# Query attention: the causal mask of the key-major scores applied to the probabilities by VectorE, in place of a product with the identity on TensorE

**Profiler page.** The page is one execution under the profiler, slowest core; times in us unless marked ns, Lnnn a source line. Parts: engine busy times, 40 slices in busy tenths (PEclk is TensorE's granted clock), DMA queues, the critical chain, the costliest instruction groups (busy, mean ns, idle before and its releaser), DMA issues. The chain is left out here.

```text
span 2764.0 us, 33703 instructions
## 1 busy us (share of the span) xinstructions
PE 2310.9 (84%) x12546; PEld 1605.2 (58%) x12546; DVE 1297.5 (47%) x2316; ACT 877.4 (32%) x1693; POOL 627.2 (23%) x770
## 2 busy tenths in 40 slices
PE   4999979778776788699888966999888996699995
PEld 3444448446554466599866744555545665566664
DVE  4777633466653565775351233454424554322222
ACT  1455545332231422533143422333224222122221
POOL 4111020432333234331113742000013000122222
PEclk9999989788887689799978976999978996699998
DMA  3000000300000403000031330000000004411113
GB/s 81 1 1 2 1 31 1 29 1 1 1 1 1 125 3 99 9 1 1 1 120 33 102 103 5 1 1 1 1 12 26 1 1 162 149 35 33 33 29 110
DMA packets 48988, 93.08 MB, mean 34 GB/s; under 512 B 17938, under 2 KB 33310, under 8 KB 47040
## 3 DMA queue, kind: packets, MB, share of 16 engines
q1 hardware_dynamic: 30120, 55.52, 6.2%
q0 software_dynamic: 15456, 26.42, 4.0%
q10 hardware_dynamic: 3256, 9.00, 1.1%
HBM read 68.13 MB, written 22.78 MB: 33 GB/s over the span
## 5 line engine op out<-in xcount | busy, mean ns | idle before, releaser
L656 PE MATMUL m_ps<-m_w,m_xt 128*128 (+1 forms) x744 | 295.0, 538 | 0.3 <-issue 0.3
L1013 DVE TENSOR_TENSOR m_hid<-m_act_g,m_ps 128x229 f32<-128x229 f32 (+1 forms) x168 | 64.6, 384 | 366.6 <-ACT m_act_g L826 366.6
L656 PEld LDWEIGHTS m_ps<-m_w,m_xt 128*128 128x128 f32 (+1 forms) x744 | 135.3, 193 | 102.2 <-issue 87.1
L690 PE MATMUL m_ps<-m_w,m_ht 114*128 (+2 forms) x744 | 179.0, 381 | 2.1 <-ACT m_y L847 1.5
L3091 DVE TENSOR_REDUCE ta_mx<-ta_ps_s 128x2 f32<-128x1024 f32 x128 | 150.7, 1219 | 50.3 <-PE ta_ps_s L2934 50.2
L1811 PE MATMUL sb_ps<-sb_uh,s_abc 128*128 128x276 f32 x768 | 152.6, 295 | 5.9 <-POOL sb_ul L1917 5.9
L763 POOL DMA_INDIRECT s_y<-m_y,m_slot x84 | 83.0, 989 | 292.9 <-ACT m_y L847 292.9
L3049 ACT ACTIVATE ta_pt<-ta_ps_s 128x1024 f32<-128x1024 f32 x128 | 124.6, 1023 | 67.7 <-PE ta_ps_s L2950 66.9
L690 PEld LDWEIGHTS m_ps<-m_w,m_ht 114*128 114x128 f32 (+2 forms) x744 | 133.0, 190 | 18.4 <-issue 3.4
L1811 PEld LDWEIGHTS sb_ps<-sb_uh,s_abc 128*128 128x128 f32 x768 | 124.4, 192 | 7.2 <-POOL sb_ul L1917 3.9
L826 ACT ACTIVATE m_act_g<-m_ps 128x229 f32<-128x229 f32 (+2 forms) x186 | 65.4, 352 | 195.3 <-PE m_ps L656 195.3
(11 more groups left out here) (761 smaller groups left out, 5202.3 us busy)
## 6 DMA issues: line engine op xcount, KB each, us to landing
m_w<-in_m_w SPq DMA_DIRECT2D x8, 2144.0 KB, 9.1
m_w<-in_m_w SPq DMA_DIRECT2D x1, 5120.0 KB, 20.0
f_w<-in_f_w SPq DMA_DIRECT2D x27, 128.0 KB
tx_w<-in_L_txt_w SPq DMA_DIRECT2D x2, 1024.0 KB, 5.9
s_rows<-f_rows SPq DMA_DIRECT2D x2, 1008.0 KB
s_extra<-f_zero SPq DMA_DIRECT2D x1, 2016.0 KB
s_rows<-m_rows ACTq DMA_DIRECT2D x6, 336.0 KB
s_rows<-g_xn ACTq DMA_DIRECT2D x6, 336.0 KB
```

What stands on the lines that cost most here:

```text
L656: mm = nc.tensor.matmul(ps[0:n, u_bank(q, c), 0:2 * (f1 - f0)], xt[q % 2][:, k, 0:n], both[:, :, k, f0:f1], start=(k == 0), stop=(k == KD ...
L690: mm = nc.tensor.matmul(ps[0:n, Y_BANK, 0:D], ht[q % 2][0:FT[f], f, 0:n], of[0:FT[f], f * D:(f + 1) * D], start=(f == 0), stop=(f == NF - 1))
L1013: v.tensor_tensor(hid[q % 2][:, f0:f1], act_g[q % len(act_g)][:, f0:f1], ps[:, u_bank(q, c), f1 - f0:2 * (f1 - f0)], ALU.mult).then_inc(hi ...
```

**Timings so far.**

- time, median of 3 runs: 2762.54 us (2761.4 to 2765.12)
- the profiled execution: 2765.85 us, span 2764.0 us, mean granted TensorE clock 0.883
- query attention in the trace: from about 1687 us to about 2020 us of the span
- busy over the whole span: PE 2310.9 us (84%), PEld 1605.2 (58%), DVE 1297.5 (47%), ACT 877.4 (32%), POOL 627.2 (23%)
- DVE row maxima (L2647), 64: 56.4 us, mean 882 ns
- ACT exponentials (L2597), 64: 58.6 us, mean 915 ns

**Computes.**

```python
k = x @ Wk                                   # x: (4, 549, 256), one head of 32 for keys and values
v = x @ Wv
q = jnp.einsum('btc,qcd->bqtd', x, Wq)       # 8 query heads of 32
wei = jnp.einsum('bqtd,bsd->bqts', q, k) * scale
causal = jnp.tril(jnp.ones((t, t), dtype=bool))
wei = jnp.where(causal, wei, -jnp.inf)
wei = jax.nn.softmax(wei, axis=-1)
out = jnp.einsum('bqts,bsd->btqd', wei, v)
out = out.reshape(b, t, -1)
return out @ Wp + bp
```

**Change tried.** The two matmuls with the identity behind the scores by key are gone. In their place VectorE takes, after the exponential, the minimum of the diagonal block of the probabilities with a table `cap` of 0 (masked) and 1e30 (kept), in place. The table is made once at the start of the stage from `mask_k`. The product with the values waits for VectorE instead of ScalarE in units 1 to 3 of a step. Unit 3 has two diagonal blocks. The masks of the scores by query and of the image rows stay as they are.

```diff
+        cap = sc.sb("cap", [P, P])
@@
+        masked_done = sc.sem("masked_done")
@@ scores_by_key
                         c = 0 if t < 3 else 2 * P
-                        by_key(o[:, :, c:c + T - t * P], b, I + t * P, I + (t + 1) * P, s, t * P, False)
-                        mm = masked(o[:, :, c:c + P], w.mask_k)
+                        mm = by_key(o[:, :, c:c + T - t * P], b, I + t * P, I + (t + 1) * P, s, t * P, True)
@@ with_values
-                pe.wait_ge(act_took, by_act["P", m])
+                if j == 0:
+                    pe.wait_ge(act_took, by_act["P", m])
+                else:
+                    pe.wait_ge(masked_done, (NTL - 1) * s + j)
@@ VectorE
             chain = Chain(dve, own)
+            chain.step(nc.vector.tensor_scalar(cap[:], w.mask_k[:].bitcast(F32), 0.0, BIG, ALU.is_ge, ALU.mult))
@@
+            def mask_probabilities(i):
+                dve.wait_ge(act_took, by_act["P", i])
+                for c in (0, 2 * P) if of_unit(i)[1] == NTL - 1 else (0,):
+                    p = pt[:, i % 4, :, c:c + P]
+                    last = ve.tensor_tensor(p, p, cap[:].rearrange("p (a n) -> p a n", a=1).to_broadcast([P, 2, P]),
+                                            ALU.min)
+                last.then_inc(masked_done, 1)
@@ loop of VectorE
                 if ti_batch(i) is not None:
                     take_turned_image(ti_batch(i))
+                if 0 <= i < UNITS and of_unit(i)[1] > 0:
+                    mask_probabilities(i)
                 if 0 <= i + LEAD < UNITS:
                     maxima(i + LEAD)
```

**After the run.** New time over old: 1.0049, so close to no change.

The changed kernel is slower: 2775.73 us median of 19 runs against 2765.69 us of the kernel before in 19 runs on the same chips, ratio 1.0049 with a 95% interval of 1.0037 to 1.0060, so 13.6 us (10 to 17); the two medians themselves differ by 10.0 us. I had forecast a gain of 11.5 us.

A forecast was written before the change was run, and what follows sets the result against it. TensorE was taken to set the pace, busy 35.09 of 40 us at the full clock. Removing 17.3 us and giving back 5.8 left 11.5 us of gain, the table costing some 0.2: 2751 us, between 2745 and 2759.

The forecast's parts named there:

- 5.8 us given back on VectorE: Query attention: minima lose 0.3 to 0.4 us a step in two tight places of VectorE's chain, 5 to 6 us.
- The removed work: Query attention: 128 identity products in 64 pairs, each pair holding TensorE 0.27 us, 1.08 us a step, 17.3 us.
- The added work: Query attention: 64 minima of 128x256 on VectorE, 0.35 to 0.4 us each, some 24 us, for which VectorE has room.
- The place named: Last unit of a step: two minima, about 0.75 us, follow the exponential, ahead of the next row maximum.
- The rival: Tight places: minima delay every maximum in full, 4 x 0.37 us a step against 1.08 saved; 2769 us; slower 0.04.

**Why the prediction was wrong.**

**The main cause is TensorE's granted clock, which the prediction left at 1.00.** The prediction took durations at the full clock, since the rows showed 1.00 in the middle of the stage, and summed 17.3 us off TensorE less 5.8 us given back on VectorE. A price for a changed clock did not stand in its sum. Taking work off TensorE made its clock fall more often. Low time, the time at 1.2 GHz, is 2 x length x (1 - granted clock). In the 275 us that hold the attention's steps it was 5.5 and 22 us in two traces of before (clocks 0.99 and 0.96), and 55 and 60 us in two of after (0.90 and 0.89). Over whole executions the mean clock was 0.8825 in 41 runs of before and 0.8750 in 19 of after, 45 us more low time (37 to 52). Each us of it cost 0.32 us in the mean of all runs and 0.38 us in one step that took 20.67 us instead of 17.12 at a mean clock of 0.77. So the clock cost 14 to 17 us.

That the missing products did most of this, and not the new minima, three changes to the kernel show. With products and minima both taken out the low time was as long (49 us over before, 37 to 62), and that kernel was 0.27% slower than before though it does less work (the table of 1 us aside). With the products left in and the minima added it was 15 us over before (5 to 25), so the minima lengthen it somewhat too. And with eight products per step of the same kind put back, unread, in the wait at the step's end, it went from 45 to 19 us over before, and the time from 0.49% to 0.23% above before.

**What TensorE did before a fall.** Most falls begin in the third and fourth steps of a sequence (a step is four units, some 17 us), which hold two long waits of TensorE each, 1.15 to 1.7 us at a time for VectorE's copy of the turned maxima (the second steps hold one), and where it is least busy: 14.6 of 17.1 us in the kernel before (85%), 14.2 of 17.4 us in the changed one (82%). In the second steps of the first two sequences, 88 to 97% busy, the clock stayed at 1.00 in all traces of all kernels. A fall need not begin in such a wait: one in the changed kernel, read in rows of half a microsecond, began with TensorE busy, 2.2 us after a wait of 1.44 us had ended. The busy share of a step does not settle it alone: the same step fell in one trace of a kernel and not in another, such steps are 85% busy also with products and minima both out (13.8 of 16.3 us), where the clock fell far more often than before, and steps that are 88% busy when undisturbed fell in the kernel with the eight products put in. Nor does idle time alone: one more minimum in each wait (0.4 us) took the low time from 45 to 81 us over before, but with the last minima moved behind the copy a longer one (0.7 us) left it where it was (32 and 35 us over before). What decides between a fall and none is not settled by these runs. The Trainium skill, "TensorE: Matmul & The Clock Gate", section "What's actually happening", says that the lower clock is the default and activity releases it, and that there are two levels; the rows agree on both levels and on the direction.

**The removed work was over-sized.** The prediction gave a pair of products 0.27 us, the distance from its start to that of the next product: 1.08 us a step. Measured from the scores ahead of the pair to the values behind it, the distance shrank from 0.67 to 0.49 us, by 0.18 us. Over a whole step at the full clock, with products and minima both out, it was 0.6 to 0.8 us (20.98 to 20.41, 14.91 to 14.28, 19.92 to 19.29, 17.12 to 16.33, 17.00 to 16.18). So the gain at the full clock was about 0.7 x 16 = 11 us, not 17.3. Without the pair, part of its time is left as a gap ahead of the values.

**The added work was about right.** A minimum took 0.424 us (0.35 to 0.4 predicted), and the prediction had the minima give back 5.8 us of the gain, by their place ahead of the next maximum. At the full clock the changed kernel's steps were 0.12 to 0.41 us longer than those of the kernel without products and minima (14.52 and 14.28, 19.41 and 19.29, 16.59 and 16.18), some 4 us in all; with the products left in, the minima cost 0 to 0.28 us a step, some 3 us. The minima alone made the kernel 7 us slower (0.26%; 3.6 to 10.8 us), but 5 us of that go with their 15 us of low time. The place named was right too: at the step's end the two minima of the last unit hold the next maximum back by 0.26 us, and TensorE's wait grows from 1.24 to 1.50 us. With these two moved behind the copy, the kernel was 0.12% above before instead of 0.49%, with full-clock steps as short as without minima (14.28 us); of these 10 us about 4 are the clock's. The table took 1.2 us instead of 0.2, once.

**The sum as measured:** 11 us gained at the full clock, 3 to 4 us given back by the minima, 1 us for the table, 14 to 17 us by the clock: 7 to 11 us slower, against 13.6 measured (10 to 17). Up to 3 us more may lie where two minima meet an addition of GpSimd, at the end of three sequences, and take 1.84 instead of 0.76 us (TensorE's longest wait of the loop, 1.79 us, stands behind one of them); no run took that apart. By the times alone, products out (0.27%) and minima in (0.26%) add up to both (0.49%) within the error.

**The rival came nearer, but not by its mechanism.** It had the minima delay every maximum in full, 1.48 us a step and 6.4 us slower in all. At the full clock they cost 0.12 to 0.41 us a step, less than the products had; by the sum above, without the clock the kernel would not have been slower.

**What to carry to other kernels.**

Where TensorE sets the pace but waits a microsecond or more in each round of a loop, work taken off it is not a plain gain: read the granted clock of the stage in short stretches, ask whether the change makes the least busy round idler still, and put a chance on the clock falling. A stage at 1.00 in the kernel before does not promise 1.00 after the change, and one trace tells little of how often the clock falls: compare the mean clock over many runs. And put operations added to another engine behind, not ahead of, the one that TensorE waits for.

**What the runs showed of the hardware that I had not expected.**

A kernel with less work on TensorE and none added to its loop elsewhere was slower: with the 128 products taken out and nothing but the table (1.2 us) put in, 0.27% (0.09 to 0.45), with the clock at 1.2 GHz for 55 of 275 us where it was 5.5 and 22 us in two traces of the kernel before.

VectorE's minimum was held up by GpSimd's addition. Two of them usually take 0.76 us; in the three places where they met it they took 1.83 to 1.84 us, one of them 1.50 us, and the addition 1.39 instead of 1.27 us (timeline of the kernel after, end of a sequence):

```profile
1808.15 1.84 DVE L2651 TENSOR_TENSOR q2s_pt<-q2s_pt,q2s_cap 128x256 f32<-128x256 f32 x2
1808.31 1.39 POOL L2302 TENSOR_TENSOR q2s_ctx<-q2s_part 128x512 f32<-128x512 f32 x1 [127.03 <-DVE q2s_part L2704]
```

With the late minima, which do not meet it, none took more than 0.427 us. The Trainium skill, "SBUF — State Buffer", section "Who interferes with whom", says that a VectorE instruction with two SBUF inputs contends with a GpSimd instruction that reads SBUF; the trace agrees, both minima's inputs and the addition's being in SBUF.
